# Down projection: a ring of 20 rounded weight tiles instead of 16, statistics moved into the next column, and two kinds of loads moved to ScalarE's queue

**Profile.** The page is one execution under the profiler, slowest core; times in us unless marked ns, Lnnn a source line. Parts: engine busy times, 40 slices in busy tenths (PEclk is TensorE's granted clock), DMA queues, the critical chain, the costliest instruction groups (busy, mean ns, idle before and its releaser), DMA issues.

```text
span 2610.6 us, 30684 instructions; the slowest of 8 cores (2589.0 to 2610.6 us)
## 1 busy us (share of the span) xinstructions
PE 2425.9 (93%) x11056; PEld 1088.3 (42%) x11056; DVE 1602.7 (61%) x2253; ACT 228.0 (9%) x326; POOL 24.9 (1%) x50
## 2 busy tenths in 40 slices
PE   7998687589999999999999999999999899999996
PEld 3443233234444444444444444444444343443442
DVE  7765646647566565565665665655565846657567
ACT  2221222220000000000000000000000000000002
POOL 0000000000000000000000000000000000000000
PEclk9999798889999999999999999999999999999998
DMA  8776566662222122122232232222297255275373
GB/s 232 208 202 204 161 157 145 167 168 91 71 70 92 65 81 81 65 97 97 89 104 90 92 110 83 103 97 73 88 321 228 69 170 193 57 219 161 93 230 142
DMA packets 162885, 343.78 MB, mean 132 GB/s; under 512 B 73120, under 2 KB 73168, under 8 KB 145968
## 3 DMA queue, kind: packets, MB, share of 16 engines
q1 hardware_dynamic: 157744, 314.10, 39.8%
q0 software_dynamic: 4992, 27.72, 3.1%
HBM read 290.91 MB, written 35.65 MB: 125 GB/s over the span
## 4 chain that ended last, share of the span: by engine, by line
PE 77%; DMA 7%; DVE 7%; SPq 3%; issue 2%; DVEq 2%; ACT 1%; POOL 0%; ACTq 0%; POOLq 0%
PE BANK L455 25%; PE BANK L454 25%; PE BANK L480 11%; PE BANK L481 10%; DMA STG<-wq 2%; DMA STG<-prj 1%; DMA prj_sc<-PSPL 1%; DVEq L497 1%; SPq L259 1%; PE BANK L373 1%; PE BANK L374 1%; DMA PT<-P 1%; DVE TMP L739 1%; DMA STG<-x_t 1%; DMA XT<-XL 1%
## 5 line engine op out<-in xcount | busy, mean ns | idle before, releaser
L705 DVE SCALAR_TENSOR_TENSOR FF<-BANK,USC,SG 128x512 f32<-128x512 f32 x96 | 71.8, 748 | 489.1 <-PE BANK L455 489.1
L480 PE MATMUL BANK<-WD,FR 128*128 128x512 bf16 x896 | 339.6, 379 | 0.0
L481 PE MATMUL BANK<-WD,FR 128*128 128x512 bf16 x896 | 339.6, 379 | 0.0
L454 PE MATMUL BANK<-XT,GA 128*128 128x512 bf16 x768 | 291.1, 379 | 0.0
L455 PE MATMUL BANK<-XT,GA 128*128 128x512 bf16 x768 | 291.1, 379 | 0.0
L454 PE MATMUL BANK<-XT,UA 128*128 128x512 bf16 x768 | 291.1, 379 | 0.0
L455 PE MATMUL BANK<-XT,UA 128*128 128x512 bf16 x768 | 291.1, 379 | 0.0
L454 PE MATMUL BANK<-XT,GB 128*128 128x512 bf16 x768 | 291.1, 379 | 0.0
L455 PE MATMUL BANK<-XT,GB 128*128 128x512 bf16 x768 | 291.1, 379 | 0.0
L454 PE MATMUL BANK<-XT,UB 128*128 128x512 bf16 x768 | 291.1, 379 | 0.0
L455 PE MATMUL BANK<-XT,UB 128*128 128x512 bf16 x768 | 291.1, 379 | 0.0
(11 more groups left out here) (124 smaller groups left out, 2816.7 us busy)
## 6 DMA issues: line engine op xcount, KB each, us to landing
FR<-f_sc SPq DMA_DIRECT2D x112, 512.0 KB, 4.6
RAW<-down SPq DMA_DIRECT2D x192, 256.0 KB, 4.2
WS<-gate SPq DMA_DIRECT2D x47, 1024.0 KB, 4.9
WS<-up SPq DMA_DIRECT2D x47, 1024.0 KB, 4.9
STG<-x_t SPq DMA_DIRECT2D x64, 256.0 KB, 5.8
STG<-wq SPq DMA_DIRECT2D x64, 256.0 KB, 4.8
STG<-prj SPq DMA_DIRECT2D x64, 256.0 KB, 3.9
f_sc<-FR SPq DMA_DIRECT2D x28, 512.0 KB, 2.6
```

The source lines that it names most:

```text
L454: e.matmul(bank[:], lw, XT[:, k0:k0 + 4, d * 128:d * 128 + 128], start=d == 0, stop=False)
L480: e.matmul(BANK[c][:], f[:, 0, cs], WD[t % NOUT][:], start=ix == 0, stop=False)
L481: mm = e.matmul(BANK[c][:], f[:, 1, cs], WD[t % NOUT][:], start=False, stop=False)
L705: e.scalar_tensor_tensor(ff[:], BANK[2 * (sq % 4) + 1][:], USC[:, ic:ic + 1], SG[sq % 2][:], MUL, MUL).then_inc(s_fu, 1)
```

**Old kernel.**

- device time, median of 3: 2614.84 us
- profiled execution: 2612.16 us, span 2610.6 us on the slowest core (core 7); the others 2589.0 to 2605.6 us
- TensorE / VectorE / ScalarE busy: 93% / 61% / 9% of the span
- down stage, first to last matmul (core 7): starts at 1876.8 us and 2584.6 us
- its matmuls: 3072 of 128x128 by 128x512
- rounding one tile on VectorE, mean of its four instructions (L496, L498, L500, L502): 422, 294, 692, 693 ns
- one chunk at a column's end on VectorE, mean of L739, L741, L743: 685, 693, 694 ns
- mean granted clock of TensorE, core 7: 0.967

**Reference program.**

```python
# x: (4, 2048, 2048) f32; gate_w, up_w: (2048, 6144); down_w: (6144, 2048)
def _quantized_matmul(x, w, scale):
    wq = w.astype(jnp.float8_e4m3fn).astype(x.dtype)
    return jnp.einsum('bsi,io->bso', x, wq) * scale

x = _layernorm(x + attention(x, WQ, bQ, WK, bK, WV, bV, proj))
f = silu(_quantized_matmul(x, gate_w, gate_scale)) * _quantized_matmul(x, up_w, up_scale)
x = _layernorm(x + _quantized_matmul(f, down_w, down_scale))
```

**Modification.** The ring WD grows from 16 to 20 tiles; the four new ones lie in the 4 KB that the sixth FR buffer had, so FR shrinks from 6 to 5. The statistics of a column's 8 chunks are no longer taken between the chunks but in the next column, one after each of the rounds of tiles 8 to 15. Four of the 8 rounds that stood between the chunks come before the first chunk, the other four stay after chunks 0 to 3. The FR loads, the scale row DSCB and the 8 loads of ACC (1 MB each) are issued from ScalarE's queue; SyncE's queue holds the RAW loads alone. On ScalarE the ACC loads alternate with FR loads 5 to 12, each of which waits for its buffer.

```diff
-NFR, NRAW, NOUT = 6, 4, 16
+NFR, NRAW, NOUT = 5, 4, 20
+NEARLY = NOUT - 16
@@ SBUF
-          enumerate((R + 24 * KB, R + 28 * KB, R + 108 * KB, R + 112 * KB, R + 116 * KB, W4A_OFF))]
+          enumerate((R + 24 * KB, R + 28 * KB, R + 108 * KB, R + 112 * KB, R + 116 * KB))]
-    WD = [at(f"WD{i}", [128, 512], BF16, R + i * KB) for i in range(NOUT)]
+    WD = [at(f"WD{i}", [128, 512], BF16, R + i * KB if i < 16 else W4A_OFF + (i - 16) * KB) for i in range(NOUT)]
@@ SyncE: load_f, DSCB and the ACC loads leave this queue
         for t in range(8, 4 * IC):
             load_raw(t)
-            hq, ix = divmod(t, IC)
-            if t < 24 and t % 2 == 0:
-                c = (t - 8) // 2
...
-                e.dma_start(out=ACC[:, c, :], in_=xn_sc[lq]).then_inc(s_accin, 16)
-            i = D_ORDER[ix]
-            while done_f < 4 * NLOAD:
-                fh, fk = divmod(done_f - NFR, NLOAD)
-                freed = fh * IC + D_ORDER.index(NHOME + fk)
-                if freed + 6 > t:
-                    break
-                load_f(done_f)
-                done_f += 1
@@ VectorE
+        def stats(hq, c):
+            e.bn_stats(BST2[:, c, hq, :], ACC[:, c, 512 * hq:512 * hq + 512])
+
         for hq in range(4):
-            for ix in range(8, IC):
+            for ix in range(8, IC + (NEARLY if hq < 3 else 0)):
                 round_down(hq * IC + ix)
+                if hq and ix < 16:
+                    stats(hq - 1, ix - 8)
...
                 e.tensor_tensor(ACC[:, c, hs], ACC[:, c, hs], TMP[:], ADD).then_inc(s_acc, 1)
                 e.wait_ge(s_acc, n)
-                e.bn_stats(BST2[:, c, hq, :], ACC[:, c, hs])
-                if hq < 3:
-                    round_down((hq + 1) * IC + c)
-                else:
+                if hq == 3:
+                    stats(3, c)
                     need(e, s_y, c - 1)
                     rstd_of(e, BST2[:, c], RSTD[c % 2], NMR[c % 2]).then_inc(s_ln2, 1)
+                elif c < 8 - NEARLY:
+                    round_down((hq + 1) * IC + NEARLY + c)
@@ ScalarE, after the last silu
+        for fl in range(NFR):
+            load_f(fl)
+        e.wait_ge(s_F, NSEQ)
+        e.dma_start(out=DSCB[:], in_=dsc_d).then_inc(s_dsc, 16)
+        for c in range(8):
+            lq = 4 + c if c < 4 else c - 4
+            e.wait_ge(s_U, NSEQ)
+            e.wait_ge(s_xst[(7 - lq) % 2], 16 * ((7 - lq) // 2 + 1))
+            e.dma_start(out=ACC[:, c, :], in_=xn_sc[lq]).then_inc(s_accin, 16)
+            load_f(NFR + c)
+        for fl in range(NFR + 8, 4 * NLOAD):
+            load_f(fl)
```

More of the change, by code:

```diff
@@ L307, in sync_program @@
                     load_ws(j)
[L309 to L315, removed]
-            else:
[L317 to L325, removed]
         for t in range(8, 4 * IC):
             load_raw(t)
-            hq, ix = divmod(t, IC)
-            if t < 24 and t % 2 == 0:
-                c = (t - 8) // 2
-                lq = 4 + c if c < 4 else c - 4
-                e.wait_ge(s_xst[(7 - lq) % 2], 16 * ((7 - lq) // 2 + 1))
-                e.dma_start(out=ACC[:, c, :], in_=xn_sc[lq]).then_inc(s_accin, 16)
-            i = D_ORDER[ix]
-            while done_f < 4 * NLOAD:
-                fh, fk = divmod(done_f - NFR, NLOAD)
-                freed = fh * IC + D_ORDER.index(NHOME + fk)
-                if freed + 6 > t:
-                    break
-                load_f(done_f)
-                done_f += 1
-        for fl in range(done_f, 4 * NLOAD):
-            load_f(fl)
         for c in range(8):
@@ L845, in scalar_program, with load_f @@
             e.activation(SG[sq % 2][:], BANK[2 * (sq % 4)][:], AF.Silu, scale=GSC[:, ic:ic + 1]).then_inc(s_sg, 1)
+        def load_f(fl):
+            hq, k = divmod(fl, NLOAD)
+            if fl < 2:
+                e.wait_ge(s_fs[0], 16 * (NLOAD // 2))
+                e.wait_ge(s_fs[1], 16 * (NLOAD // 2))
+            elif fl < NFR:
+                e.wait_ge(s_U, NSEQ)
+            else:
+                phq, pk = divmod(fl - NFR, NLOAD)
+                e.wait_ge(s_Dt, phq * NIOUT + D_ORDER.index(NHOME + pk) + 1)
+            e.dma_start(out=FR[fl % NFR][:].rearrange("p t k->p (t k)"), in_=f_sc[NHOME + k]).then_inc(s_fl[fl % NFR], 16)
+        for fl in range(NFR):
[4 more added lines that the diff above has]
+            lq = 4 + c if c < 4 else c - 4
+            e.wait_ge(s_U, NSEQ)
+            e.wait_ge(s_xst[(7 - lq) % 2], 16 * ((7 - lq) // 2 + 1))
[3 more added lines that the diff above has]
+            load_f(fl)
         for c in range(8):
```

**Effect.** Run time went down by 1.1%.

The changed kernel takes 2590.26 us, the median of its five runs; its ratio to the kernel before is 0.9893 (95% interval 0.987 to 0.9916). By the ratio the change saves about 28 us (0.0107 x 2614; 22 to 34 by the interval), where 43 were forecast.

The account below looks back on a forecast made before the run. TensorE was taken to set the down stage's pace, losing time at three column ends. The sum was 2614.8 - 44 (missing matmuls) + 1 (ACC loads between FR loads) = 2572 us, between 2562 and 2587.

Parts of the forecast that it names:

- the three column ends: Down stage, three 70 us windows: 248, 255 and 267 matmuls where 325 would fit; 205 missing, 44 us to gain.
- The first wait: Column ends: RAW loads behind FR loads keep VectorE about 5 tiles ahead; with RAW alone in the queue, this wait goes.
- The second wait: Column ends: VectorE's 4.2 us per chunk against TensorE's 3.44; without statistics 3.5, last four 1.4, so this wait goes.
- the term for the ACC loads between the FR loads: First column: seven ACC loads between FR loads; FR's four tiles of slack, 14 us, cover most; 1 to 2 us lost.
- The rival that was named: ScalarE's queue: seven ACC/FR pairs served singly need 114 us against 38; 76 us waiting, 2647 us; slower by over 0.2%: 0.03.
- the lower clock: Column ends: after each wait TensorE runs some microseconds at a lower clock; waits themselves are 30.1 us in all.

**Why the prediction was right in direction and wrong in size.**

Forecast were 2572 us (2562 to 2587) from 2614.84; measured were 2590.26 us, with a ratio of 0.9893 (0.987 to 0.9916), by which 2614.84 us become 2587: about 28 us saved, at the far end of the stated range. In what follows "stage" is the down stage from first to last matmul, as a mean of the eight cores: 706.1 us before the change, 674.6 after.

**What was to be gained.** The forecast was that the three column ends would give back 44 us, counted as 205 missing matmuls. They did: in a kernel with the whole change and, besides, all eight ACC loads issued ahead of the first FR load that waits, the stage was 663.0 us, 43.1 less than before, and 3072 matmuls at 0.2155 us would need 662.0.

**The first wait, TensorE for a rounded tile.** The forecast said that RAW loads stand behind FR loads which wait for TensorE, so that VectorE can't get ahead, and that moving the FR loads to another queue cures it. Right. With the FR loads moved to ScalarE's queue alone, and ring, FR buffers, ACC loads and statistics as before, all these waits (9 or 10 per core, 17 to 21 us) vanished, the stage was 683.8 us and the kernel took 2587.76 us. This is the main cause of the measured gain: 22.3 us of stage come from the queue move by itself, and by the time of the slowest core that kernel can't be told from the whole change (ratio 0.9903, 0.9882 to 0.9924).

**The second wait, TensorE for a scaled bank.** The forecast said that VectorE needs 4.2 us per chunk against TensorE's 3.44, that 3.5 would be left without the statistics, and that the last four chunks would cost 1.4. That the wait would go was right, and so was the mechanism; but the statistics got credit that belongs to the four early rounds. By the timeline a chunk took 4.42 us before and 4.04 us with the statistics gone, not 3.5: the mean durations that were added up leave out the gaps between dependent instructions and, with the statistics gone, a wait of 0.31 us for the add. With the statistics put back between the chunks and all else as changed, the stage stayed at 674.3 us against 674.6, and no core waited for a bank. With the statistics moved but the ring back at 16, so that all eight rounds stand between the chunks, TensorE still waited 2.0 to 2.6 us at each column's end. What cures this wait is that four of the eight rounds come ahead of the first chunk, for which the ring of 20 makes room: VectorE falls behind in four chunks and catches up in the other four. Together the two parts are worth 683.8 - 663.0 = 20.8 us of stage. Moving the statistics without the larger ring removes about 12 of them (that stage took 681.7 us, and 9.7 of these lie in the first 40 tiles, where the ACC loads come); with the larger ring it adds nothing.

**What was given back.** This is the step that failed: the term for the ACC loads between the FR loads. The forecast counted on four tiles of slack, 14 us, to cover ACC loads that landed in 9.5 us and FR loads that landed in 6.8 us, and allowed 1 to 2 us. The true price is 11.6 us of stage: 674.6 us in the changed kernel against 663.0 with nothing altered but the ACC loads issued ahead of the FR loads that wait. All eight cores waited 7.6 to 11.3 us for FR in the first column, which before had no such wait. The landing times came from a kernel in which the ACC loads went out over 46 us (1887 to 1933 us) and mostly before the first FR buffer was reloaded (1922 us). In the changed kernel the first ACC load goes out at 1895.9 us, the other seven wait 37 us behind FR loads, and then all go out in 21 us with an FR load each. There 1.5 MB every 3.45 us are 456 GB/s, where 313 flowed, and landings grew to 18.2 us for ACC and 16.7 for FR. The kernel in which the landing times were read did not load the DMA engines less: on its slowest core they were busy for 0.93 and 0.96 of the two 40 us stretches and moved 296 and 321 GB/s. But there six of the eight ACC loads were on their way before the FR reloads began. In the changed kernel the DMA engines were busy for only 0.67 of the 40 us before the pairs, at 224 GB/s; with the ACC loads first it was 0.97 and 311 GB/s. An estimate from the bytes gives the size: with a RAW tile of 256 KB in each 3.45 us the pairs ask for 532 GB/s, so after the 24 us of seven pairs 219 x 24 = 5.3 million bytes are left over, 17 us at 313 GB/s, where the slack was 14. The seven pairs alone, 11.0 million bytes or 35 us at 313 GB/s, would just have fitted into the 38 us of seven tiles and slack; the RAW loads don't fit in with them.

**The rival that was named** was that the pairs are served strictly one after another, 76 us of waiting and 2647 us. It had the right place and the wrong size, because it added up the landing times of loads that overlap.

**Place in the queue or bytes of the moment.** With the ACC loads left on SyncE's queue between the RAW loads, and only the FR loads moved, the first 40 tiles took 138.1 us and no FR load was waited for: it isn't the ACC loads as such that cost. With the ACC loads issued at the same tiles, but from GpSimd's queue, the stage was 670.5 us. About a third of the loss goes and two thirds stay, so most of it is the bytes that are asked for at one moment. With a sixth FR buffer and the ring back at 16 the loss was about 2 us smaller. The exact split is open, since the queues may not share the DMA engines evenly.

**The sum.** In stage time: 706.1 - 22.3 (FR loads on their own queue) - 20.8 (four early rounds in a ring of 20, and the statistics) + 11.6 (ACC loads between FR loads) = 674.6 us. The terms are differences between the stages of these kernels, so the sum closes by itself. The time of the slowest core fell by about 28 us, with 22 to 34 in the interval, so the 31.5 of the stage are not contradicted. What makes single times differ more than the stage does is how the cores reach it: the latest one began it at 1887.4 us in the changed kernel's profile, at 1876.8 before, and between 1870.2 and 1879.8 in the profiles of five variants of it. The work ahead of the stage is the same in all of them; what sets that spread was not tested.

**What to carry to other kernels.**

A DMA that waits for a compute engine holds back everything issued behind it in its queue. Here the same pattern held the RAW loads back before the change (22 us) and the ACC loads after it, which then came in one burst (12 us). What waits for nothing goes out ahead of the first load that waits, even if it is needed last. Size such a stretch by all the bytes asked for in it against the rate that a busy stretch shows. Landing times read where the same loads went out spread over more time don't carry over, even if the DMA engines were as busy there. And when several parts could cure one wait, put each back alone.

**What the runs showed of the hardware.**

- With the DMA engines busy for 0.95 to 0.99 of 40 us (from the 45th us of the stage on, changed kernel), the eight cores moved 311 to 357 GB/s, 326 on the mean. The highest is core 4, which starts the stage first:

```profile
1900.00:1940.00 40.00, 35.33 (x162) 15.75 (x164) 29.97 (x59) 0.00 (x0) 0.00 (x0) 1.00 0.99 357
```

  The Trainium skill ("HBM Reference", Specifications (TRN2)) puts a core's share at about 358 GB/s when both cores of a pair stream; core 4 was at that figure in this stretch, and the mean 9% under it.
- How long a load takes to land depends on what else is asked for: for the FR loads of 512 KB issued from 44 to 69.5 us after the stage's start, the median of a core was 6.2 to 8.5 us before the change, 5.8 to 9.8 us when the ACC loads had gone ahead, 11.1 to 16.9 us between them in one queue, and 14.1 to 16.7 us beside them on another. A queue without ACC loads did not make them land sooner, and the RAW loads, on a third queue, went from 8.5 to 10.6 us up to 14.4 to 18.4 us.
- A short wait can cost more than its length. These are the matmuls of core 2 in the changed kernel after its fourth wait for FR (timeline):

```profile
1976.51 0.45 PE L448 MATMUL BANK<-WD,FR 128*128 128x512 bf16 x1 [2.79 <-DMA FR<-f_sc]
1976.75 0.63 PE L449 MATMUL BANK<-WD,FR 128*128 128x512 bf16 x1
1977.18 0.63 PE L448 MATMUL BANK<-WD,FR 128*128 128x512 bf16 x1
1977.61 0.63 PE L449 MATMUL BANK<-WD,FR 128*128 128x512 bf16 x1
```

They start 0.43 us apart instead of 0.2155, which is the lower of the two clock levels, 1.2 GHz, and they go on so until 1979.7 us; the granted clock of 1975 to 2010 us is 0.95. After the three waits before it (1.44, 3.21 and 1.78 us) the matmuls lasted 0.38 us as always, so not every wait is followed by the lower clock, although the forecast had it so. On this core five waits add up to 10.1 us and the first 40 tiles became 12.6 us longer.
